# Forming the products of gathered vectors and direction components on ScalarE instead of VectorE, in the fourth layer of a graph network

## The chip, the cores and the metric

The kernel runs on one core of a Trainium2 chip. The metric is the device time of one execution, in microseconds (us). Its engines here are TensorE (PE; its weight loads are shown apart, as PEld), VectorE (DVE), ScalarE (ACT), GpSimd (POOL) and SyncE (SP).

## The reference

Four graph layers act on 12,500 nodes with 32 features and 212,500 edges that are sorted by destination; each layer works on `h = relu(layernorm(x))` and adds its result to `x`. Only the fourth, layer 3, is touched. Cut to what matters, with the constant factors left out:

```python
src, dst = edge_index
R = relu(edge_weight[:, None] @ w1 + b1) @ w2 + b2     # per edge: 384 = 6 blocks of 8 x 8 weights
Y = spherical_harmonics(edge_attr_3)                   # from the unit direction r, 3 components
F = h[src]                       # per edge: 8 scalars F0 (8) and 8 vectors F1 (8 x 3)
# per edge, over the harmonics of order 0, 1, 2, the sums of
#   R[u, v] * F0[v],  R[u, v] * (F1[v] . r),  R[u, v] * F0[v] * r,
#   R[u, v] * F1[v],  R[u, v] * (F1[v] x r),  R[u, v] * (F1[v] . r) * r
# give a message of 8 scalars and 8 vectors (32 numbers)
out = zeros(...).at[dst].add(msg)
```

The dot products and cross products need all nine products of a vector's three components with the three components of r.

## The kernel before, in words

Edges lie 128 to a tile, one edge to a partition. A unit is TJ = 4 tiles (512 edges), a body is BU = 4 units, and there are 104 bodies, so 416 units. `flow` writes out the first two bodies and loops over the others. Each engine has a program of its own for a unit, and `staged` orders its stages, each with a lag: a stage with lag 1 works, in iteration u, on unit u - 1. Here an iteration is what one engine does between two starts of its unit. The engines meet only through semaphores; `wait_units(eng, sem, i, u, back)` waits until the semaphore's unit u - back is done. The order in which an engine takes its stages is the order written in the tuple given to `staged`. Each engine has two programs; the one that runs here is `narrow`, with windows of W = 64 nodes (the shapes 128x64 of L1844 in the rows show it).

For a unit u of layer 3:

- SP loads the edge weights (L1798) and, for every second unit, the indices of a later gather (L525).
- POOL gathers the source rows of h, one indirect DMA to a tile (L1814), into `rows`, which holds four units. Before that it waits for `spread` and for `f_r_done` of the unit four back (L1810, L1811).
- ACT, in one iteration: `spreads` (lag 1): three copies, of the 8 scalars into `f_d` (L1833), of the vectors with their order of axes turned into `f_x` (L1834), and of the directions from `by_edge`, seen as `r3`, into `r` (L1835). It waits for the gather, for `prods` and for `msg_done`, each of two units back. Then `hidden` (lag 0): the hidden layer `hid` (L1825). Then `hot` (lag 2): the one-hot matrices of the destinations, four activations (L1844) and, after a wait on its own `away_done`, one more (L1849).
- PE, in one iteration: `weights` (lag 0): the 384 weights of each edge, per tile (L1870), once `prods` says that DVE has used that tile's bank. `window_sums` (lag 1): sums over the edges of a destination (L1883, L1884, L1886), once `hots` and `msg_done` allow. `fold_outputs` (lag 2, L1904).
- DVE, in one iteration, in this order: `sum_b` (lag 1, L1970), `f_by_r` (lag 0, L1930), `direct` (lag 1, L1977, gives `msg_done`), `cross` (lag 0, two subtractions, L1938 and L1940), `dot` (lag 0, L1945), `reduce` (lag 2, L1994), `add` (lag 3, L2005), `products` (lag 0: L1957 twice and L1961 four times, gives `prods`).

`f_by_r` forms all nine products per vector for the four tiles in one DVE instruction, with both inputs broadcast, into `f_r`, of which there is one copy. `cross` takes differences of two of the nine, `dot` sums three of them; both write the halves of `f_x` and `f_d` that ACT's copies leave free.

Of the kernel before, what the change touches and what calls it, by code (L numbers as in the profile page):

```python
# [28 lines left out]
ALU = mybir.AluOpType  # L29
# [3 lines left out]
P = 128  # L33
# [7 lines left out]
TJ = 4  # L41
# [53 lines left out]
def wait_units(eng, sem, i, u, back=0, per=1, bu=BU):  # L95


    w = before(i, u, back, bu)
    if w is not None:
        eng.wait_ge(sem, (w[0] * bu + w[1] + 1) * per)  # L100
# [12 lines left out]
def staged(stages, bu=BU):  # L113

    def unit(i, u):
        for f, lag in stages:
            if before(i, u, lag, bu) is not None:
                f(*before(i, u, lag, bu))

    def drain(i, u):  # L120
        for f, lag in stages:
            if lag > u:
                f(*before(i, u, lag, bu))
    return unit, drain


def build(nc, A, out):
    with ExitStack() as ctx:
# [6 lines left out]
        def local(own, name, shape, dt=F32):  # L135

            n_sem[0] += 1
            return own.enter_context(nc.sbuf_tensor(f"{name}_{n_sem[0]}", shape, dt))
# [1631 lines left out]
        with ExitStack() as own:  # L1770
# [8 lines left out]
            f_x = local(own, "f_x", [P, 2, TJ, 3, 16])  # L1779
            one = local(own, "one", [P, 1])  # L1780
            halves = local(own, "halves", [P, W])
            f_r = local(own, "f_r", [P, TJ, 8, 9])
            prod = big[:, 0:2 * TJ * 640].rearrange("p (s j c) -> p s j c", s=2, j=TJ)
            b_sum = local(own, "b_sum", [P, TJ, 8])
            msg = local(own, "msg", [P, 2, TJ, 24])
# [7 lines left out]
            with nc.Block() as block:  # L1793
# [11 lines left out]
                @block.gpsimd  # L1805
                def _(pool):
                    def unit(i, u):
                        if u % 2 == 0:
                            pool.wait_ge(idx_in[u // 2], 16 * (i + 1))
                        wait_units(pool, spread, i, u, BU)  # L1810
                        wait_units(pool, f_r_done, i, u, BU)  # L1811
                        pool.sem_inc(may_gather, 1)
                        for j in range(TJ):
                            pool.indirect_dma_start(  # L1814
                                out=rows[:, u, j, :], out_offset=None, in_=h_table,
                                in_offset=bass.IndirectOffsetOnAxis(ap=idx[:, u // 2, (u % 2) * TJ + j:(u % 2) * TJ + j + 1],
                                                                    axis=0)).then_inc(gathered[u], 16)
                    flow(pool, unit)

                @block.scalar  # L1820
                def _(a):
                    def hidden(i, u):
                        wait_slot(a, dist_in, i, u)
                        wait_units(a, r_done, i, u, 2, TJ)
                        a.activation(hid[0:64, u % 2, :], dist[:, u % 2, :], ACT.Relu, bias=cols[0:64, 2:3],  # L1825
                                     scale=cols[0:64, 1:2]).then_inc(hid_done, 1)

                    def spreads(i, u):

                        wait_gathered(a, gathered, i, u)  # L1830
                        wait_units(a, prods, i, u, 2, TJ)
                        wait_units(a, msg_done, i, u, 2)
                        a.copy(f_d[:, u % 2, :, 0:8], rows[:, u, :, 0:8])  # L1833
                        a.copy(f_x[:, u % 2, :, :, 0:8], rows[:, u, :, 8:32].rearrange("p j (v o) -> p j o v", o=3))  # L1834
                        a.copy(r[:, u % 2], r3[:, bass.ds((i * BU + u) * TJ, TJ), :]).then_inc(spread, 1)  # L1835

                    def program(narrow):
                        width = W if narrow else P

                        def hot(i, u):  # L1840

                            wait_units(a, hots, i, u, 1)
                            for j in range(TJ):
                                last = a.activation(away[:, j, 0:width], iota[:, 0:width], ACT.Abs,  # L1844
                                                    bias=dst_rel[narrow][:, bass.ds((i * BU + u) * TJ + j, 1)], scale=-1.0)
                            last.then_inc(away_done, 1)
                            wait_units(a, away_done, i, u)
                            wait_units(a, summed, i, u, 2, adds(narrow))
                            a.activation(oh[:, u % 2, :, 0:width], away[:, :, 0:width], ACT.Relu, bias=one[:],  # L1849
                                         scale=-1.0).then_inc(hots, 1)  # L1850
                        unit, drain = staged(((spreads, 1), (hidden, 0), (hot, 2)))
                        flow(a, unit, tail=drain)
                    a.wait_ge(set_up, 1)
                    split(a, program)
# [59 lines left out]
                def _(v):  # L1914
# [7 lines left out]
                    def program(narrow):  # L1922
                        rounds = adds(narrow)

                        def f_by_r(i, u):

                            wait_units(v, spread, i, u)
                            wait_units(v, x_done, i, u, 1)
                            wait_units(v, dot_done, i, u, 1)
                            v.tensor_tensor(f_r[:].rearrange("p j v (o k) -> p j (v o) k", k=3),  # L1930
                                            rows[:, u, :, 8:32].unsqueeze(3).broadcast_to([P, TJ, 24, 3]),
                                            r[:, u % 2].unsqueeze(2).broadcast_to([P, TJ, 24, 3]), ALU.mult).then_inc(f_r_done, 1)

                        def cross(i, u):
                            wait_units(v, f_r_done, i, u)
                            wait_units(v, prods, i, u, 2, TJ)
                            x = f_x[:, u % 2, :, :, 8:16].rearrange("p j o v -> p j v o")
                            v.tensor_tensor(x[:, :, :, 0:2], f_r[:, :, :, 7:1:-5], f_r[:, :, :, 5:7],  # L1938
                                            ALU.subtract).then_inc(x_step, 1)
                            v.tensor_tensor(x[:, :, :, 2:3], f_r[:, :, :, 3:4], f_r[:, :, :, 1:2],  # L1940
                                            ALU.subtract).then_inc(x_done, 1)

                        def dot(i, u):
                            wait_units(v, f_r_done, i, u)
                            v.tensor_reduce(f_d[:, u % 2, :, 8:16], f_r[:, :, :, 0:9:4], AX_X, ALU.add).then_inc(dot_done, 1)  # L1945

                        def products(i, u):
                            wait_units(v, x_step, i, u)
                            wait_units(v, x_done, i, u)
                            wait_units(v, dot_done, i, u)  # L1950
                            wait_units(v, b_summed, i, u, 2)
                            wait_units(v, summed, i, u, 2, rounds)
                            cut = prod[:, u % 2]
                            for j in range(TJ):
                                if j % 2 == 0:
                                    v.wait_ge(r_done, (i * BU + u) * TJ + j + 2)
                                    v.tensor_tensor(cut[:, j:j + 2, 0:256].rearrange("p j (a v) -> p j a v", v=16),  # L1957
                                                    banks[:, j:j + 2, 0:256].rearrange("p j (a v) -> p j a v", v=16),
                                                    f_d[:, u % 2, j:j + 2, :].unsqueeze(2).broadcast_to([P, 2, 16, 16]),
                                                    ALU.mult)  # L1960
                                v.tensor_tensor(cut[:, j, 256:640].rearrange("p (u o v) -> p u o v", o=3, v=16),  # L1961
                                                ps[j][:, 256:384].rearrange("p (u v) -> p u v", v=16).unsqueeze(2).broadcast_to([P, 8, 3, 16]),
                                                f_x[:, u % 2, j].unsqueeze(1).broadcast_to([P, 8, 3, 16]),
                                                ALU.mult).then_inc(prods, 1)
# [44 lines left out]
                                reduce(i, u, j)  # L2009
                                add(i, u, j)  # L2010
                        if narrow:
                            unit, drain = staged(((sum_b, 1), (f_by_r, 0), (direct, 1), (cross, 0), (dot, 0),
                                                  (lambda i, u: reduce(i, u, 0), 2), (lambda i, u: add(i, u, 0), 3),
                                                  (products, 0)))
                        else:
                            unit, drain = staged(((sum_b, 1), (direct, 1), (f_by_r, 0), (cross, 0), (dot, 0), (all_rounds, 1),
                                                  (products, 0)))
                        flow(v, unit, tail=drain)
                    split(v, program)
# [56 lines left out]
```

## Time and profile before

| | |
|---|---|
| three runs | 9671.11, 9692.12, 9697.05 us; median 9692.12 us |
| profiled execution | 9692.32 us, its span 9690.5 us |
| busy over the span | PE 86%, PEld 41%, DVE 72%, ACT 22%, POOL 67% |
| mean granted TensorE clock | 0.938 |

Busy is the share of the span in which an engine executed; layers differ much in it, so the shares of the whole span say little of one layer. Layer 3 is the last quarter of the span.

### The profile page before, as it was taken

Reading aid. Unit: us, or ns where it says so; the run is one execution under the profiler, and the core shown is the slowest. Engines: PE = TensorE matmul, PEld = TensorE weight load, DVE = VectorE, ACT = ScalarE, POOL = GpSimd, SP = SyncE. Lnnn points to the kernel's source line nnn. Section 1 sums busy time; section 2 is a strip of 40 time slices with the busy share of each in tenths; the row PEclk is TensorE's granted clock in tenths of the full one; section 3 lists DMA queues with packets and bytes.
Section 4 is the critical chain, followed back from the end, with each engine's and each line's share of the span. In section 5 each row is a group of like instructions: output and inputs, shape, how many; then the busy total and the mean of one; then the engine's idle time right before and its main releaser. Section 6 shows DMA issues by size and latency. Waiting matters only on the chain. (4 is left out here: it accounts for less than half of the span.)

```text
span 9690.5 us, 184872 instructions
## 1 busy us (share of the span) xinstructions
PE 8338.6 (86%) x44922; PEld 3949.3 (41%) x45259; DVE 6950.4 (72%) x15891; ACT 2145.5 (22%) x5635; POOL 6494.0 (67%) x6446
## 2 busy tenths in 40 slices
PE   5889888885899999968999999766568999999998
PEld 3333333332444444444444444355523444444443
DVE  4666666666666666655555555689859999999998
ACT  1222222221000000001111111100024444444444
POOL 2777777774777777736777777577606666666665
PEclk9897888897999999979999999999969999999999
DMA  3222222223222222222333333322201111111111
GB/s 79 66 67 66 68 67 67 67 67 47 39 41 41 41 41 41 41 25 57 69 70 71 70 71 69 64 74 74 64 18 35 35 35 35 35 35 35 35 35 34
DMA packets 680818, 506.50 MB, mean 52 GB/s; under 512 B 376556, under 2 KB 519213, under 8 KB 680622
## 3 DMA queue, kind: packets, MB, share of 16 engines
q1 hardware_dynamic: 457710, 404.30, 15.7%
q0 software_dynamic: 192512, 99.64, 8.5%
q10 hardware_dynamic: 30528, 1.74, 0.2%
q8 instruction: 31, 0.51, 0.0%
q14 instruction: 37, 0.30, 0.0%
HBM read 436.89 MB, written 68.10 MB: 52 GB/s over the span
## 5 line engine op out<-in xcount | busy, mean ns | idle before, releaser
L1814 POOL DMA_INDIRECT rows<-h_table,idx x1664 | 1573.0, 945 | 807.8 <-issue 777.3
L508 POOL DMA_INDIRECT rows<-h_table,idx x1664 | 1643.9, 988 | 604.5 <-issue 491.9
L1315 POOL DMA_INDIRECT rows<-h_table,idx x1344 | 1354.6, 1008 | 633.9 <-issue 400.7
L946 POOL DMA_INDIRECT rows<-h_table,idx x1344 | 1385.0, 1030 | 516.1 <-issue 395.0
L1331 PE MATMUL banks<-big 128*128 128x512 bf16 x6132 | 1409.2, 380 | 83.4 <-DVE chosen L1445 55.8
L968 PE MATMUL banks<-big 128*128 128x512 bf16 x6131 | 1382.5, 380 | 26.7 <-issue 25.9
L1870 PE MATMUL banks<-w2m,hid 128*128 128x384 f32 x3328 | 1274.5, 513 | 81.0 <-ACT hid L1825 76.7
L1331 PEld LDWEIGHTS banks<-big 128*128 128x128 bf16 x6300 | 603.4, 98 | 878.6 <-issue 214.0
L1139 DVE SCALAR_TENSOR_TENSOR z<-zc 128x512 f32<-128x512 f32 x376 | 370.8, 986 | 710.1 <-ACT zc L1389 710.1
L968 PEld LDWEIGHTS banks<-big 128*128 128x128 bf16 x6300 | 597.6, 99 | 689.7 <-issue 4.5
L799 DVE TENSOR_TENSOR_SCAN run<-keep,run,banks 32x512 f32<-32x512 f32 x415 | 525.5, 1266 | 491.9 <-PE banks L714 490.8
L1961 DVE TENSOR_TENSOR big<-banks,f_x 128x384 f32<-128x384 f32 x1664 | 840.2, 546 | 0.0
L1870 PEld LDWEIGHTS banks<-w2m,hid 128*128 128x128 f32 x3328 | 563.8, 189 | 585.7 <-DVE big L1961 346.8
L1029 DVE TENSOR_SCALAR big<-code_row,group_code 128x512 bf16<-128x512 int16 x2100 | 626.1, 362 | 115.8 <-DMA code_row<-codes_dram 115.3
L1437 DVE TENSOR_SCALAR big<-code_row,group_code 128x512 bf16<-128x512 int16 x2100 | 639.4, 371 | 0.0
L1957 DVE TENSOR_TENSOR big<-banks,f_d 128x512 f32<-128x512 f32 x832 | 569.9, 685 | 24.1 <-PE banks L1870 0.9
L702 PE MATMUL banks<-feat,wzb 128*64 128x512 f32 x832 | 552.7, 752 | 8.7 <-issue 3.9
L1883 PE MATMUL banks<-big,h_nm 128*64 128x512 f32 x1664 | 452.4, 613 | 112.2 <-issue 66.2
L690 PE MATMUL banks<-ident,rows 128*32 128x128 f32 x1664 | 291.9, 305 | 297.3 <-DMA rows<-h_table,idx 296.9
L714 PE MATMUL banks<-hid,w2x 65*32 65x512 f32 x832 | 516.6, 707 | 0.0
L756 ACT ACTIVATE hid<-banks,cols 64x512 f32<-64x512 f32 x416 | 283.8, 682 | 892.9 <-PE banks L702 892.9
L481 PE MATMUL banks<-oh,z 128*64 128x64 f32 x3328 | 237.2, 225 | 269.0 <-DVE acc L495 264.6
(251 smaller groups left out, 11636.5 us busy)
## 6 DMA issues: line engine op xcount, KB each, us to landing
rows<-h_table,idx POOLq DMA_INDIRECT x6016, 2.4
dst_b<-in_dst_row SPq DMA_DIRECT2D x416, 128.0 KB
z<-z_dram SPq DMA_DIRECT2D x416, 128.0 KB, 2.6
dist<-in_dist SPq DMA_DIRECT2D x416, 128.0 KB
feat<-in_eaT SPq DMA_DIRECT2D x752, 64.0 KB
z_dram<-z SPq DMA_DIRECT2D x336, 128.0 KB
keep<-keep_dram SPq DMA_DIRECT2D x416, 64.0 KB
by_edge<-in_eaT SPq DMA_DIRECT2D x416, 64.0 KB, 1.9
```

What stands on the lines that cost most here:

```text
L508: pool.indirect_dma_start(out=rows_of(u, j), out_offset=None, in_=table, in_offset=bass.IndirectOffsetOnAxis(ap=idx[:, u // 2, (u % 2) * T ...
L702: last = pe.matmul(ps[2][0:64, :], wzb[:, u % 2, :], feat[:, u % 2, :], start=True, stop=True)
L946: pool.indirect_dma_start(out=rows[:, u, j, :], out_offset=None, in_=h1_table, in_offset=bass.IndirectOffsetOnAxis(ap=idx[:, u // 2, (u % ...
L968: last = pe.matmul(ps[5][:, :], table[:, k, g * P:(g + 1) * P], masks[:, g, :], start=(g == 0 and k == 0), stop=(g == GROUPS - 1 and k == 2))
L1029: last = v.tensor_scalar(masks[:, g, :], code_row[:], group_code[:, g:g + 1], None, ALU.is_equal)
L1315: pool.indirect_dma_start(out=rows[:, u // 2, j, u % 2, :], out_offset=None, in_=h_table, in_offset=bass.IndirectOffsetOnAxis(ap=idx[:, u ...
L1331: last = pe.matmul(ps[4][:, :], table[:, k, g * P:(g + 1) * P], masks[:, g, :], start=(g == 0 and k == 0), stop=(g == GROUPS - 1 and k == 2))
L1437: last = v.tensor_scalar(masks[:, g, :], code_row[:], group_code[:, g:g + 1], None, ALU.is_equal)
L1814: pool.indirect_dma_start(out=rows[:, u, j, :], out_offset=None, in_=h_table, in_offset=bass.IndirectOffsetOnAxis(ap=idx[:, u // 2, (u % 2 ...
L1870: pe.matmul(ps[j][:, 0:384], hid[:, u % 2, j * P:(j + 1) * P], w2m[:], start=True, stop=True).then_inc(r_done, 1)
L1957: v.tensor_tensor(cut[:, j:j + 2, 0:256].rearrange("p j (a v) -> p j a v", v=16), banks[:, j:j + 2, 0:256].rearrange("p j (a v) -> p j a v ...
L1961: v.tensor_tensor(cut[:, j, 256:640].rearrange("p (u o v) -> p u o v", o=3, v=16), ps[j][:, 256:384].rearrange("p (u v) -> p u v", v=16).u ...
```

## The change

`f_r` gets two copies and another layout. ACT fills it: in `spreads`, for each of the four tiles j and each component k, one activation multiplies the tile's 24 vector numbers by the k-th direction component of its edge, which is the instruction's scale, one number per partition. These twelve come ahead of the three copies; the copy of `r` moves ahead of the other two and signals `f_r_done`, and `spread` is signalled by the copy into `f_x`. ACT waits for two more semaphores, `dot_done` and `x_done` of two units back. DVE loses `f_by_r`; `cross` comes in its place, ahead of `direct`, and `dot` behind `direct`; `products` waits for `spread` as well. POOL no longer waits for `f_r_done`.

```diff
-            f_r = local(own, "f_r", [P, TJ, 8, 9])
+            f_r = local(own, "f_r", [P, 2, TJ, 24, 3])
...
                         wait_units(pool, spread, i, u, BU)
-                        wait_units(pool, f_r_done, i, u, BU)
...
                         wait_units(a, msg_done, i, u, 2)
+                        wait_units(a, dot_done, i, u, 2)
+                        wait_units(a, x_done, i, u, 2)
+                        for j in range(TJ):
+                            for k in range(3):
+                                a.activation(f_r[:, u % 2, j, :, k], rows[:, u, j, 8:32], ACT.Copy,
+                                             scale=r3[:, bass.ds((i * BU + u) * TJ + j, 1), k])
+                        a.copy(r[:, u % 2], r3[:, bass.ds((i * BU + u) * TJ, TJ), :]).then_inc(f_r_done, 1)
                         a.copy(f_d[:, u % 2, :, 0:8], rows[:, u, :, 0:8])
-                        a.copy(f_x[:, u % 2, :, :, 0:8], rows[:, u, :, 8:32].rearrange("p j (v o) -> p j o v", o=3))
-                        a.copy(r[:, u % 2], r3[:, bass.ds((i * BU + u) * TJ, TJ), :]).then_inc(spread, 1)
+                        a.copy(f_x[:, u % 2, :, :, 0:8], rows[:, u, :, 8:32].rearrange("p j (v o) -> p j o v", o=3)).then_inc(spread, 1)
...
-                        def f_by_r(i, u):
-
-                            wait_units(v, spread, i, u)
-                            wait_units(v, x_done, i, u, 1)
-                            wait_units(v, dot_done, i, u, 1)
-                            v.tensor_tensor(f_r[:].rearrange("p j v (o k) -> p j (v o) k", k=3),
-                                            rows[:, u, :, 8:32].unsqueeze(3).broadcast_to([P, TJ, 24, 3]),
-                                            r[:, u % 2].unsqueeze(2).broadcast_to([P, TJ, 24, 3]), ALU.mult).then_inc(f_r_done, 1)
...
                             x = f_x[:, u % 2, :, :, 8:16].rearrange("p j o v -> p j v o")
-                            v.tensor_tensor(x[:, :, :, 0:2], f_r[:, :, :, 7:1:-5], f_r[:, :, :, 5:7],
+                            by_r = f_r[:, u % 2].rearrange("p j (v o) k -> p j v (o k)", o=3)
+                            v.tensor_tensor(x[:, :, :, 0:2], by_r[:, :, :, 7:1:-5], by_r[:, :, :, 5:7],
                                             ALU.subtract).then_inc(x_step, 1)
...
                         def products(i, u):
+                            wait_units(v, spread, i, u)
                             wait_units(v, x_step, i, u)
...
-                            unit, drain = staged(((sum_b, 1), (f_by_r, 0), (direct, 1), (cross, 0), (dot, 0),
+                            unit, drain = staged(((sum_b, 1), (cross, 0), (direct, 1), (dot, 0),
                                                   (lambda i, u: reduce(i, u, 0), 2), (lambda i, u: add(i, u, 0), 3),
                                                   (products, 0)))
```

## Rows read from the trace of the kernel before

**Rows 1.** Busy time of each engine in stretches of the span.

```profile
core 0: us, PE busy (x) PEld busy (x) DVE busy (x) ACT busy (x) POOL busy (x), PEclk, DMA share, GB/s
...
7290.00:9660.00 2370.00, 2253.46 (x10796) 954.54 (x10796) 2319.95 (x5821) 1133.93 (x3743) 1568.74 (x1660) 1.00 0.16 35
```

**Rows 2.** Waits, 7290 to 9660 us: who waited for whom, us, times, longest.

```profile
ACT f_d L1833 <- DVE msg L1977: 1182.8, 408, 3.2
...
PE banks L1883 <- issue: 66.2, 307, 2.9
PE banks L1883 <- DVE msg L1977: 43.4, 101, 0.4
```

**Rows 3.** DVE in order of time, one iteration: start us, us, what.

```profile
8508.50 0.69 DVE L1970 TENSOR_REDUCE b_sum<-big 128x32 f32<-128x512 f32 x1
8509.11 0.45 DVE L1930 TENSOR_TENSOR f_r<-rows,r 128x288 f32<-128x288 f32 x1
8509.47 0.25 DVE L1977 TENSOR_TENSOR msg<-b_sum,r 128x96 f32<-128x96 f32 x1
8509.64 0.26 DVE L1938 TENSOR_TENSOR f_x<-f_r 128x64 f32<-128x64 f32 x1
8509.81 0.21 DVE L1940 TENSOR_TENSOR f_x<-f_r 128x32 f32<-128x32 f32 x1
8509.93 0.28 DVE L1945 TENSOR_REDUCE f_d<-f_r 128x32 f32<-128x96 f32 x1
8510.13 0.68 DVE L1994 TENSOR_REDUCE node_out<-banks 128x32 f32<-128x512 f32 x1
8510.73 0.20 DVE L2005 TENSOR_TENSOR acc<-acc,banks 32x64 f32 x1
8510.91 0.69 DVE L1957 TENSOR_TENSOR big<-banks,f_d 128x512 f32<-128x512 f32 x1
8511.52 1.01 DVE L1961 TENSOR_TENSOR big<-banks,f_x 128x384 f32<-128x384 f32 x2
8512.45 0.68 DVE L1957 TENSOR_TENSOR big<-banks,f_d 128x512 f32<-128x512 f32 x1
8513.05 1.01 DVE L1961 TENSOR_TENSOR big<-banks,f_x 128x384 f32<-128x384 f32 x2
8514.09 0.69 DVE L1970 TENSOR_REDUCE b_sum<-big 128x32 f32<-128x512 f32 x1
```

**Rows 4.** Line L1970 by source: durations min/median/max, first and last start.

```profile
L1970 DVE TENSOR_REDUCE b_sum<-big x416: 685/686/687, 7295.7 to 9657.6; 128x32 f32<-128x512 f32 x139
```

**Rows 5.** ACT in order of time, one iteration.

```profile
8509.81 0.22 ACT L1833 COPY f_d<-rows 128x32 f32<-128x32 f32 x1 [2.92 <-DVE msg L1977]
8509.94 0.32 ACT L1834 COPY f_x<-rows 128x96 f32<-128x96 f32 x1
8510.16 0.20 ACT L1835 COPY r<-by_edge 128x12 f32 x1
8510.26 0.81 ACT L1825 ACTIVATE hid<-dist,cols 64x512 f32<-64x512 f32 x1
8510.98 1.05 ACT L1844 ACTIVATE h_nm<-iota,dst_rel 128x64 f32<-128x64 f32 x4
8512.15 0.51 ACT L1849 ACTIVATE h_nm<-h_nm,one 128x256 f32<-128x256 f32 x1
```

**Rows 6.** ACT's groups: count, busy us, mean ns, idle before.

```profile
L1844 ACT ACTIVATE h_nm<-iota,dst_rel 128x64 f32<-128x64 f32 x1664 | 436.7, 333 | 0.0
L1834 ACT COPY f_x<-rows 128x96 f32<-128x96 f32 x416 | 133.5, 321 | 0.0
L1833 ACT COPY f_d<-rows 128x32 f32<-128x32 f32 x416 | 90.6, 218 | 1194.5 <-DVE msg L1977 1182.8 <-DMA rows<-h_table,idx 11.6
L1835 ACT COPY r<-by_edge 128x12 f32 x408 | 80.4, 197 | 0.0
L409 ACT ACTIVATE big<-big 128x98 f32<-128x98 f32 x4 | 1.1, 285 | 105.9 <-DVE big L400 105.9
L1173 ACT ACTIVATE cols<-cols 96x1 f32<-96x1 f32 x3 | 0.6, 203 | 12.9 <-DVE cols L1156 12.9
```

**Rows 7.** Register work of ACT's queue for L1844 (ACTq), ns.

```profile
L1844 ACTq FUSED_REGOPS  x68: 42/46/52, 8504.4 to 8595.8; - x68
```

**Rows 8.** PE in order of time, one iteration.

```profile
8508.81 0.81 PE L1870 MATMUL banks<-w2m,hid 128*128 128x384 f32 x2
8509.83 1.08 PE L1883 MATMUL banks<-big,h_nm 128*64 128x512 f32 x4 [0.21 <-issue]
...
8512.16 3.04 PE L1870 MATMUL banks<-w2m,hid 128*128 128x384 f32 x8
8515.42 1.08 PE L1883 MATMUL banks<-big,h_nm 128*64 128x512 f32 x4 [0.21 <-issue]
```

**Rows 9.** POOL in order of time, layer 3.

```profile
8510.33 0.94 POOL L1814 DMA_INDIRECT rows<-h_table,idx  x1 [1.02 <-issue]
8511.57 0.94 POOL L1814 DMA_INDIRECT rows<-h_table,idx  x1 [0.30 <-issue]
...
8514.07 0.94 POOL L1814 DMA_INDIRECT rows<-h_table,idx  x1 [0.30 <-issue]
8515.92 0.94 POOL L1814 DMA_INDIRECT rows<-h_table,idx  x1 [0.90 <-issue]
```

**Rows 10.** PE's group L1870: count, busy us, mean ns, idle before.

```profile
L1870 PE MATMUL banks<-w2m,hid 128*128 128x384 f32 x3324 | 1271.8, 513 | 4.3 <-DVE big L1961 3.1
```

More of the change, by code:

```diff
@@ L1937, in cross @@
                             x = f_x[:, u % 2, :, :, 8:16].rearrange("p j o v -> p j v o")
-                            v.tensor_tensor(x[:, :, :, 0:2], f_r[:, :, :, 7:1:-5], f_r[:, :, :, 5:7],
+                            by_r = f_r[:, u % 2].rearrange("p j (v o) k -> p j v (o k)", o=3)
+                            v.tensor_tensor(x[:, :, :, 0:2], by_r[:, :, :, 7:1:-5], by_r[:, :, :, 5:7],
                                             ALU.subtract).then_inc(x_step, 1)
-                            v.tensor_tensor(x[:, :, :, 2:3], f_r[:, :, :, 3:4], f_r[:, :, :, 1:2],
+                            v.tensor_tensor(x[:, :, :, 2:3], by_r[:, :, :, 3:4], by_r[:, :, :, 1:2],
                                             ALU.subtract).then_inc(x_done, 1)
@@ L1944, in dot @@
                             wait_units(v, f_r_done, i, u)
-                            v.tensor_reduce(f_d[:, u % 2, :, 8:16], f_r[:, :, :, 0:9:4], AX_X, ALU.add).then_inc(dot_done, 1)
+                            v.tensor_reduce(f_d[:, u % 2, :, 8:16], f_r[:, u % 2].rearrange("p j (v o) k -> p j v (o k)", o=3)[:, :, :, 0:9:4], AX_X, ALU.add).then_inc(dot_done, 1)
                         def products(i, u):
+                            wait_units(v, spread, i, u)
                             wait_units(v, x_step, i, u)
@@ L2015, in program @@
                         else:
-                            unit, drain = staged(((sum_b, 1), (direct, 1), (f_by_r, 0), (cross, 0), (dot, 0), (all_rounds, 1),
+                            unit, drain = staged(((sum_b, 1), (direct, 1), (cross, 0), (dot, 0), (all_rounds, 1),
                                                   (products, 0)))
```

## The prediction

> **What bounds the kernel now.** The change touches layer 3 alone, so the first view is the table of stretches. Layer 3 takes 2370 of the 9690.5 us, and in it DVE is busy 2320 us (98%), PE 2253 us (95%), POOL 1569 us (66%) and ACT 1134 us (48%); TensorE's granted clock is 1.00 throughout, its higher level [rows 1]. Two engines are nearly full, so I need the waits. The long one is ACT's: 1182.8 us over 408 units, or 2.90 us a unit, at the head of `spreads`, for `msg_done`. DVE is in no long wait; PE has 66 and 43 us of gaps at L1883, for `msg` by the second row, 0.26 us a unit over 416 [rows 2]. So DVE sets the pace, PE follows it closely, and ACT has time left.
>
> The period follows from `sum_b`, which starts 416 times from 7295.7 to 9657.6 us: 2361.9 / 415 = 5.69 us a unit [rows 4]. The unit shown takes 8514.09 - 8508.50 = 5.59 us, and in it each DVE instruction starts about 0.08 us before its predecessor's end, so durations add up to more than the period; I count from start to start. Two places are looser: `products` starts 0.18 us after `add`, where 0.20 - 0.08 = 0.12 would do, and `sum_b`, which waits for the last product, starts 1.04 us after the last pair of L1961, where the earlier pair has 0.93 to its successor [rows 3]. These are the queue's own steps (waits, registers), not work.
>
> **What DVE loses.** `f_by_r` (L1930) goes. It holds DVE from 8509.11 to the start of `direct` at 8509.47: 0.36 us a unit [rows 3]. The instructions left keep their shapes and strides: `cross` and `dot` read rows of nine products laid out as before. Does the new order open a hole? `direct` needs `sum_b`'s result, over which `f_by_r` used to lie: `sum_b` ends at 8509.19. Now the two subtractions lie between, (9.64 to 9.81) + (9.81 to 9.93) = 0.29 us, so `direct` starts at 9.11 + 0.29 = 9.40, 0.2 us after its input [rows 3]. No hole. `products` gets a seventh wait, for `spread`, at the very place where issue already shows; against it one stall of `cross` on the result of DVE's own instruction just ahead goes. An extra wait is bounded by 0 and by about 0.1 us (the 0.06 us that six waits and `add` leave uncovered, with one more such step, as an estimate); the stall that goes could give back up to that 0.06. I take +0.03. DVE's period: 5.69 - 0.36 + 0.03 = 5.36 us, with 5.27 and 5.43 as ends.
>
> **What ACT gains.** Its unit now runs from 8509.81 to 8512.66, 2.85 us [rows 5]; over all units it is 5.69 - 1194.5/412, or 2.79 us [rows 4, 6]. When one unit follows another with no gap, the usual overlap of 0.09 us comes off (L1833 has 0.22 us and its successor starts 0.13 after it [rows 5]): 2.70 us.
>
> Twelve activations of 128x24 with one number per partition as scale are added. No such form is in the trace. The nearest is L1844, 128x64 with one such number as bias: 333 ns each, and four in 1.05 us, so (1.05 - 0.33)/3 = 0.24 us from start to start [rows 5, 6]. Size: 98 elements against one take 285 against 203 ns, 0.85 ns an element [rows 6], so 24 instead of 64 take 40 x 0.85 = 34 ns off: 299 ns, and start to start 0.206. Strides: L1834 reads every third number and takes 321 ns for 96 elements, where 197 + 84 x 0.85 = 268 would follow from L1835; 53 ns / 96 = 0.55 ns an element [rows 6]. If writing every third number costs the same, 24 elements add 13 ns: 0.219. So the twelve cost 2.47 to 2.63 us, at most 12 x 0.24 = 2.88 if size brings nothing. The registers for their addresses are 0.046 us each in the queue [rows 7], under 0.206, and so hidden; the four of `hot` are too. The two new waits of `spreads` are on things DVE did an iteration before. They and the loop's branch stand while L1849 still runs; if they don't fit, I allow 0.05 us. ACT's unit: 2.70 + 2.47 (to 2.63) + 0 (to 0.05) = 5.17 to 5.38 us, against DVE's 5.36. I take 5.25: ACT goes from half idle to 98% and just doesn't decide.
>
> Weighed against this is the Trainium skill, "ScalarE: Activation LUTs", section "Rules for kernel authors", which budgets about 0.3 us and 0.83 ns an element for each activation with a pointer operand. Taken as a sum that would be 12 x 0.32 = 3.84 us and ACT's unit 6.54 us, the change slower by some 350 us; the 1.05 us for four activations speaks for the overlap instead [rows 5].
>
> **Is the handover late?** ACT starts `spreads` 0.09 us after `msg` ends (9.72 to 9.81) and would signal `f_r_done` 12 x 0.206 + 0.2 = 2.67 us later, 2.76 after `msg`. The `cross` that needs it comes, in the new order, 0.17 (`direct` to `dot`) + 0.20 + 0.60 + 0.18 + 0.61 + 0.93 + 0.60 + 1.04 + 0.60 = 4.93 us after `direct` starts, 4.68 after `msg` ends [rows 3]. So 1.9 us are left. `hidden` and `hot` come 2.5 us later in ACT's iteration. `hid` has over a period of lead. The one-hots are tight: L1849 ends 2.85 + 2.47 = 5.3 us after ACT's start, and PE wants them at the next `msg`, 5.36 later less the 0.09. PE may start some 0.1 us late, by the same amount each time, and that doesn't add up while ACT's unit is under the period.
>
> **PE and POOL.** PE needs 8512.16 - 8509.83 = 2.33 us for window sums and fold. The weights' eight matmuls take 3.04 us, by their modelled ends and with a wait for DVE in them [rows 8]; two take 0.81 us and one 0.51, so they start 0.30 apart, and eight need 8 x 0.30 = 2.4 [rows 8, 10]. That is 4.7 to 5.4 us: it fits under 5.36, but for the very upper end. PE's clock is at its higher level, and PE will pause less, not more. POOL needs 4 x 1.245 = 4.98 us (8510.33 to 8511.57 and so on) and then idles about 0.6 to 0.7 us more [rows 9]. It loses a wait, and `spread` now comes on ACT in the iteration before DVE's, no later than `f_r_done` did. So nothing here.
>
> **The sum.** (5.69 - 5.36) x 416 = 137 us off. At the layer's start the first vectors pass through the twelve activations before DVE can begin: + 2.5 us. Net -135 us, on the profiled execution's 9692.3 us, which is the median of the three runs to 0.2 us: **9557 us**. Its own range, by DVE's ends 5.27 and 5.43: 9520 to 9587.
>
> **The rivals.**
> ACT becomes the bound. For it: 5.25 against 5.36 is a margin of 0.11 us, or 9 ns for each of the twelve. Against: the rows give 0.206. At 0.22 to 0.24 us ACT's unit is 5.34 to 5.58, and the time 9548 to 9649 us, still faster. In the trace ACT would have no wait left, and PE would wait for `h_nm` of L1849.
>
> The twelve don't overlap, and the change is slower. The mechanism: each activation takes its scale from an address made in a register and doesn't begin until its predecessor is done. Place: ACT, start to start 0.30. Then 2.70 + 12 x 0.299 = 6.29 us a unit, + 0.60 x 416 = +250 and the start: 9945 us. It decides from 0.25 us each, (5.69 - 2.70)/12. For it: no activation here has a scale whose address changes. Against: L1844 takes its bias from such an address and overlaps, at 0.24 [rows 5]. DVE does the whole product in 0.45 us and ACT in 2.47 or more, which costs nothing only while ACT has its 2.9 us free.
> The Trainium skill, "ScalarE: Activation LUTs", section "Rules for kernel authors", says to use VectorE rather than ScalarE for a multiplication, and this rival is where that would be right.
>
> Nothing comes of it. PE's real need is near its modelled 5.4 to 5.6 us and takes DVE's place (its idle time is 0.26 us a unit), or the extra wait and holes eat the 0.36. Period 5.6 to 5.7: 9660 to 9695. For it: PE's 95%. Against: PE's gaps at L1883 are followed by waits for DVE within the weights too, so its busy share includes waiting.
>
> **How the numbers follow.** About 0.3%, 29 us, is what a measurement of this kernel can tell from no change. Chances: my forecast 0.60; ACT the bound but under the old period 0.20; nothing comes of it 0.07; slower 0.13. The range reaches from 9520, DVE's lower end, up to ACT at 0.24 us, 9645, and leaves out the last two. Faster 0.79, same 0.07, slower 0.14.
>
> **What would show it.** `sum_b`'s period at 5.36 us; DVE without L1930 and still without long waits; the twelve activations in about 2.5 us, each near 300 ns; ACT's wait for `msg` fallen from 2.90 to about 0.1 to 0.2 us a unit; layer 3 some 135 us shorter, the layers before it unchanged. I am wrong if the activations start over 0.22 us apart, if PE waits for L1849, or if `products` starts much more than 0.2 us after `add`.

## The result, and the profile after

The changed kernel takes 9549.32 us (median of four runs, 9540.69 to 9554.91) against 9692.37 us: ratio 0.9854, with a 95% interval of 0.9842 to 0.9867. The forecast was 9557 us. The profiled execution's span is 9546.7 us. A single execution below, one of run e6 with 17308 us at a mean granted clock of 0.553, stands apart from all others, whose clock is 0.93 to 0.94, and is left out of e6's ratio.

The table of stretches, as [rows 1], now with a stretch that ends inside the shorter layer 3:

```profile
core 0: us, PE busy (x) PEld busy (x) DVE busy (x) ACT busy (x) POOL busy (x), PEclk, DMA share, GB/s
0.00:2900.00 2900.00, 2352.62 (x12933) 1038.43 (x12977) 1836.06 (x3493) 654.90 (x1298) 2016.21 (x2021) 0.87 0.30 62
2900.00:7290.00 4390.00, 3719.66 (x21085) 1949.59 (x21377) 2791.42 (x6572) 359.05 (x610) 2907.57 (x2770) 0.95 0.27 55
7290.00:9500.00 2210.00, 2142.32 (x10716) 958.16 (x10717) 2151.27 (x5360) 2128.78 (x8673) 1564.71 (x1656) 1.00 0.18 37
```

In layer 3 ACT's busy time went from 48% to 96%; DVE stands at 97% (98% before), PE at 97% (95% before), and TensorE's granted clock at 1.00. `sum_b`, by source, gives the period (the mean time from one unit to the next), as [rows 4] did (columns: durations in ns, first and last start):

```profile
L1968 DVE TENSOR_REDUCE b_sum<-big x416: 685/686/689, 7293.1 to 9515.5; 128x32 f32<-128x512 f32 x139
```

(9515.5 - 7293.1) / 415 = 5.355 us a unit, where it was 5.691. Over 415 periods that is 139 of the 144 us by which the span shrank. The first `sum_b` starts 2.6 us earlier than before; in the traces below that start lies anywhere from 7284.9 to 7306.1 us, so the 2.5 us that the twelve activations were to cost at the layer's start can't be read from it.

One iteration of DVE, to be laid beside [rows 3]:

```profile
8503.43 0.69 DVE L1968 TENSOR_REDUCE b_sum<-big 128x32 f32<-128x512 f32 x1
8504.03 0.26 DVE L1935 TENSOR_TENSOR f_x<-f_r 128x64 f32<-128x64 f32 x1
8504.20 0.21 DVE L1937 TENSOR_TENSOR f_x<-f_r 128x32 f32<-128x32 f32 x1
8504.32 0.25 DVE L1975 TENSOR_TENSOR msg<-b_sum,r 128x96 f32<-128x96 f32 x1
8504.49 0.28 DVE L1942 TENSOR_REDUCE f_d<-f_r 128x32 f32<-128x96 f32 x1
8504.68 0.68 DVE L1992 TENSOR_REDUCE node_out<-banks 128x32 f32<-128x512 f32 x1
8505.28 0.20 DVE L2003 TENSOR_TENSOR acc<-acc,banks 32x64 f32 x1
8505.52 0.69 DVE L1955 TENSOR_TENSOR big<-banks,f_d 128x512 f32<-128x512 f32 x1
```

`f_by_r` is gone, `reduce` starts 1.25 us after `sum_b` where it took 1.63. But `products` starts 0.24 us after `add`, where it was 0.18 in the unit of [rows 3]. Not every unit is alike: over some 320 to 350 units of each trace this distance is 0.245 us in the mean before and 0.285 after, about 0.40 in a quarter of them. And an iteration of ACT, beside [rows 5]:

```profile
8510.23 2.58 ACT L1836 ACTIVATE f_r<-rows,by_edge 128x24 f32<-128x24 f32 x12
8512.71 0.18 ACT L1838 COPY r<-by_edge 128x12 f32 x1
8512.80 0.21 ACT L1839 COPY f_d<-rows 128x32 f32<-128x32 f32 x1
8512.92 0.31 ACT L1840 COPY f_x<-rows 128x96 f32<-128x96 f32 x1
8513.14 0.81 ACT L1824 ACTIVATE hid<-dist,cols 64x512 f32<-64x512 f32 x1
8513.86 1.05 ACT L1849 ACTIVATE h_nm<-iota,dst_rel 128x64 f32<-128x64 f32 x4
8514.94 0.51 ACT L1854 ACTIVATE h_nm<-h_nm,one 128x256 f32<-128x256 f32 x1
```

The twelve take 2.58 us. One lasts 313 ns in the mean, so they start (2.58 - 0.31)/11 = 0.206 us apart, the figure forecast, though each is 14 ns longer than the 299 of the forecast. The waits, as [rows 2]:

```profile
POOL rows L1813 <- ACT f_x L1840: 120.7, 166, 0.8
PE banks L1888 <- ACT h_nm L1854: 65.5, 203, 0.4
ACT f_r L1836 <- DVE f_d L1942: 51.6, 197, 0.3
```

ACT's 1182.8 us of waiting are down to 51.6, or 0.12 us a unit. PE now waits for ACT's one-hots, 0.16 us a unit, and POOL for `spread`. That leaves a question which this one profile cannot settle: with DVE, PE and ACT all at 96 to 97% and about half of ACT's units starting without a wait, which of them sets the 5.355 us?

### The profile page after: what moved, and what is told of

Its sections match the earlier page's. It is cut to its first block and busy times, and to the rows that moved or that the text cites. A ratio compares the mean times of both kernels' runs of the same rounds, so it can differ in the third digit from the quotient of the medians.

```text
span 9546.7 us, 194341 instructions
## 1 busy us (share of the span) xinstructions
PE 8241.6 (86%) x44922; PEld 3963.5 (42%) x45259; DVE 6801.2 (71%) x15475; ACT 3154.8 (33%) x10627; POOL 6488.5 (68%) x6446
## 5 line engine op out<-in xcount | busy, mean ns | idle before, releaser
L1875 PE MATMUL banks<-w2m,hid 128*128 128x384 f32 x3328 | 1189.0, 500 | 81.0 <-ACT hid L1824 76.8
L1836 ACT ACTIVATE f_r<-rows,by_edge 128x24 f32<-128x24 f32 x4992 | 1073.2, 313 | 62.8 <-DVE f_d L1942 51.6
L1875 PEld LDWEIGHTS banks<-w2m,hid 128*128 128x128 f32 x3328 | 594.5, 190 | 458.6 <-ACT hid L1824 76.9
L1007 ACT COPY turn_rows<-banks 128x128 f32<-128x128 f32 x84 | 22.3, 266 | 1834.4 <-PE banks L977 1834.4
```

The lines of the kernel that those rows point to most:

```text
L1836: a.activation(f_r[:, u % 2, j, :, k], rows[:, u, j, 8:32], ACT.Copy, scale=r3[:, bass.ds((i * BU + u) * TJ + j, 1), k])
L1875: pe.matmul(ps[j][:, 0:384], hid[:, u % 2, j * P:(j + 1) * P], w2m[:], start=True, stop=True).then_inc(r_done, 1)
```

## The experiments

The theory at first: DVE sets the pace, ACT has about 0.11 us to spare, and DVE's added wait costs something in its queue (the instructions of waits, register steps and loads that stand between those that compute). The rival: ACT already sets the pace. All ratios are against a "before" run on the same chip beside them (medians 9685.6 to 9694.5 us). e1, e8, e10 and e12 leave out part of the computation, and e7 puts its products in other places, so these five show costs and not usable kernels.

**Less and more work on ACT.** Three kernels from the one after: nine activations a unit, thirteen, and fifteen.

```diff
 e1:
-                        for j in range(TJ):
+                        for j in range(TJ - 1):
 e2 (range(1)) and e3 (range(3)), behind the twelve:
+                        for k in range(3):
+                            a.activation(spare[:, u % 2, k], rows[:, u, 0, 8:32], ACT.Copy,
+                                         scale=r3[:, bass.ds((i * BU + u) * TJ, 1), k])
```

> The kernel after, with nine activations a unit in place of twelve: the fourth tile's products are left out (its part of f_r is set to zero once at the start). ACT's unit falls from 5.24 to 4.62 us. Theory (DVE sets the pace at 5.36 us a unit, ACT has 0.11 us to spare): no change from the kernel after, 9549 us within 10 us; PE's wait for L1854 goes. Rival (ACT sets the pace already, since more than a quarter of its units begin without a gap and PE waits for its one-hots): the period falls towards what DVE's instructions alone need, 5.25 us or less, and the time to 9505 us or less.

> The kernel after, with one more activation of the same form a unit, into a tile that nobody reads. Theory (0.11 us of slack on ACT): 0.11 us are absorbed, then 5.24 + 0.21 = 5.45 us a unit, +39 us: 9588 us. Rival (ACT sets the pace already): the whole 0.206 x 416 = 86 us: 9635 us. If ACT had over 0.21 us to spare: 9549 us.

> The kernel after, with three more activations a unit, into a tile that nobody reads. Theory: ACT's unit 5.24 + 0.62 = 5.86 us, + 0.50 x 416 = 210 us: 9759 us, slower than the kernel before by 0.7%. Rival (ACT sets the pace already): + 0.62 x 416 = 257 us: 9806 us.

Measured: 9544.2 us (ratio 0.9851, 0.9829 to 0.9872), 9580.5 us (0.9883, 0.9861 to 0.9905) and 9747.5 us (1.0058, 1.0036 to 1.0080). Their `sum_b`:

```profile
L1969 DVE TENSOR_REDUCE b_sum<-big x416: 686/686/689, 7284.9 to 9507.9; 128x32 f32<-128x512 f32 x139
```

```profile
L1972 DVE TENSOR_REDUCE b_sum<-big x416: 686/686/689, 7297.2 to 9550.7; 128x32 f32<-128x512 f32 x139
```

```profile
L1972 DVE TENSOR_REDUCE b_sum<-big x416: 686/686/689, 7295.3 to 9718.7; 128x32 f32<-128x512 f32 x139
```

The periods are 5.357, 5.430 and 5.840 us. Taking 0.62 us of work off ACT brings nothing: the rival falls. From 13 to 15 the period grows by 0.410 us, 0.205 for each activation, so there ACT does set the pace, and DVE now waits for it at `cross` in most units of e3:

```profile
DVE f_x L1939 <- ACT r L1842: 161.5, 312, 9.1
```

Going back one step from 13 gives what ACT needs for twelve: 5.225 us, 0.13 under the period. With fifteen the change is slower than the kernel before; the price of one activation was right, and the sign of the whole hung on a margin of 0.47 us, or a little over two activations, against the old period.

**The added wait.** DVE waits for `spread` at `cross`, in place of `f_r_done`, and no longer at `products`.

```diff
                         def cross(i, u):
-                            wait_units(v, f_r_done, i, u)
+                            wait_units(v, spread, i, u)
...
                         def products(i, u):
-                            wait_units(v, spread, i, u)
```

> The kernel after, but DVE waits for spread ahead of cross, in place of f_r_done (spread is signalled last on ACT and so stands for both), and products has one wait less. Theory (the added wait lies in DVE's queue between add and products and costs 0.05 to 0.1 us a unit): products starts 0.15 to 0.20 us after add, and the time falls by 20 to 40 us to 9510 to 9530 us. Rival (that step is hidden, or ACT sets the pace): 9549 us within 8 us.

Measured: 9524.4 us (0.9827, 0.9809 to 0.9846).

```profile
8504.70 0.68 DVE L1991 TENSOR_REDUCE node_out<-banks 128x32 f32<-128x512 f32 x1
8505.30 0.20 DVE L2002 TENSOR_TENSOR acc<-acc,banks 32x64 f32 x1
8505.48 0.69 DVE L1954 TENSOR_TENSOR big<-banks,f_d 128x512 f32<-128x512 f32 x1
```

`products` follows `add` by 0.18 us in the unit shown, by 0.215 in the mean of 350 units where it was 0.285, and the period is 5.289 us: the wait cost 0.066 us a unit, 25 us in the time. Only DVE's program was touched, so PE does not set the pace of the kernel after either.

**The same, with two edits more.**

```diff
-                            wait_units(v, b_summed, i, u, 2)
                             wait_units(v, summed, i, u, 2, rounds)
...
-                        wait_units(a, msg_done, i, u, 2)
                         wait_units(a, dot_done, i, u, 2)
...
+                        wait_units(a, msg_done, i, u, 2)
+                        a.copy(f_d[:, u % 2, :, 0:8], rows[:, u, :, 0:8])
                         a.copy(r[:, u % 2], r3[:, bass.ds((i * BU + u) * TJ, TJ), :]).then_inc(f_r_done, 1)
-                        a.copy(f_d[:, u % 2, :, 0:8], rows[:, u, :, 0:8])
```

> e4 with two more edits: products drops its wait for b_summed of two units back (the wait for summed, which PE signals only after it, stands for it), and ACT waits for msg_done only ahead of the copy of r, behind the twelve activations and the copy of f_d. Theory: the waits left start products about 0.12 us after add in place of 0.18, 0.06 us a unit, down to 5.23 us, where ACT's own need (5.22 us, from the runs with 13 and 15 activations) stands: 9524 - 25 = 9499 us. Rival 1 (PE, already at 97%, is the next bound near 5.29 us): 9524 us within 8 us. Rival 2 (the queue pairs waits, so that dropping one of an even number saves nothing): 9524 us, with products still 0.18 us after add.

Measured: 9509.2 us (0.9816, 0.9803 to 0.9830), period 5.259 us, 15 us less than e4 where 25 were expected: `products` mostly comes 0.14 to 0.16 us after `add`, not 0.12. No run separates the two edits, but the trace says where the time went: the mean from `add` to `products` fell from 0.215 to 0.188 us, which is nearly all of the 0.030 us of the period, and that is the place of the wait that DVE lost.

**The multiplication back on DVE, the rest of the change kept.** DVE's instruction is back in its old place, with the old order of `direct` and `cross`, and writes the two copies of `f_r`; the twelve activations and the two waits that came with them are out. The two copies, the later signal of `spread` and the wait for it in `products` stay.

```diff
-                        for j in range(TJ):
-                            for k in range(3):
-                                a.activation(f_r[:, u % 2, j, :, k], ...)
...
+                            v.tensor_tensor(f_r[:, u % 2],
+                                            rows[:, u, :, 8:32].unsqueeze(3).broadcast_to([P, TJ, 24, 3]),
+                                            r[:, u % 2].unsqueeze(2).broadcast_to([P, TJ, 24, 3]), ALU.mult).then_inc(f_r_done, 1)
...
-                            unit, drain = staged(((sum_b, 1), (cross, 0), (direct, 1), (dot, 0),
+                            unit, drain = staged(((sum_b, 1), (f_by_r, 0), (direct, 1), (cross, 0), (dot, 0),
```

> The kernel after with the multiplication put back on DVE (one instruction a unit, into the two copies of f_r, in the place it had before) and the twelve activations taken out; POOL waits for f_r_done again. The rest of the change stays: two copies of f_r, spread signalled by the copy into f_x, the wait for spread in products. Theory (the gain is DVE's 0.36 us alone and the added wait costs 0.07): 5.69 + 0.07 = 5.76 us a unit, 9692 + 28 = 9720 us. Rival (two copies and the new signals bring part of the gain): below 9692 us.

Measured: 9718.6 us (median of all ten executions, 9716.9 without the one of 17308 us; ratio 1.0028, 1.0018 to 1.0038), period 5.77 us. So the second copy and the signals bring nothing by themselves; they cost 0.08 us a unit, and 0.07 of it lies between `add` and `products` (0.316 us in the mean, 0.245 before), where the added wait is.

**Neighbouring numbers.** The activations write 24 numbers in a row, so the products stand in other places of `f_r`.

```diff
-                                a.activation(f_r[:, u % 2, j, :, k], rows[:, u, j, 8:32], ACT.Copy,
+                                a.activation(f_r[:, u % 2, j].rearrange("p v k -> p (v k)")[:, k * 24:(k + 1) * 24], rows[:, u, j, 8:32], ACT.Copy,
```

> The kernel after with the activations writing 24 neighbouring numbers in place of every third (the products stand in other places of f_r, which changes values, not work). Theory: 313 ns for one falls to about 300 ns, but from start to start it stays 0.206 us, and the period at 5.36 us: 9549 us. Rival: the activations start closer together too, ACT's unit gets shorter by up to 0.16 us; the time stays all the same if DVE sets the pace.

Measured: 9545.9 us (0.9858, 0.9843 to 0.9874), period 5.355 us. The grouped view (mean ns behind the busy time) and one iteration:

```profile
L1836 ACT ACTIVATE f_r<-rows,by_edge 128x24 f32<-128x24 f32 x4736 | 1013.4, 300 | 55.4 <-DVE f_d L1942 49.7 <-issue 0.9
...
8502.34 2.57 ACT L1836 ACTIVATE f_r<-rows,by_edge 128x24 f32<-128x24 f32 x12
```

300 ns in place of 313, and still (2.57 - 0.30)/11 = 0.206 us apart. The stride lengthens the tail of an activation, not the distance to the next one.

**What comes next after ACT and DVE's arithmetic.** e4 with nine activations and without `dot`; the waits for `dot_done` go with it, one on ACT and one in `products`.

```diff
-                            unit, drain = staged(((sum_b, 1), (cross, 0), (direct, 1), (dot, 0),
+                            unit, drain = staged(((sum_b, 1), (cross, 0), (direct, 1),
```

> e4 with nine activations a unit (the fourth tile's products left out) and without dot (its half of f_d is set to zero once): ACT needs 4.60 us, DVE 5.29 - 0.19 = 5.10 us or less. It asks what PE needs. Theory (PE needs 5.05 us, counted from start to start): 5.10 us a unit, 9524 - 0.19 x 416 = 9445 us. Rival (PE needs what its modelled ends say, 5.2 to 5.3 us): 9490 to 9524 us.

Measured: 9521.4 us (0.9829, 0.9814 to 0.9844), period 5.284 us: nothing gained over e4. By the numbers the rival, that PE needs it, seemed to have won. But DVE in that run:

```profile
8500.53 0.69 DVE L1967 TENSOR_REDUCE b_sum<-big 128x32 f32<-128x512 f32 x1
8501.13 0.26 DVE L1936 TENSOR_TENSOR f_x<-f_r 128x64 f32<-128x64 f32 x1
8501.30 0.20 DVE L1938 TENSOR_TENSOR f_x<-f_r 128x32 f32<-128x32 f32 x1
8501.43 0.25 DVE L1974 TENSOR_TENSOR msg<-b_sum,r 128x96 f32<-128x96 f32 x1
8501.60 0.68 DVE L1991 TENSOR_REDUCE node_out<-banks 128x32 f32<-128x512 f32 x1
8502.25 0.21 DVE L2002 TENSOR_TENSOR acc<-acc,banks 32x64 f32 x1
8502.54 0.69 DVE L1954 TENSOR_TENSOR big<-banks,f_d 128x512 f32<-128x512 f32 x1
...
L1997 DVEq FUSED_REGOPS  x2: 64/127/190, 8501.4 to 8501.8; - x2
L1997 DVEq TENSOR_LOAD <-first x1: 305/305/305, 8501.4 to 8501.4; - x1
L1997 DVEq SEQ_ASSERT  x1: 23/23/23, 8502.0 to 8502.0; - x1
```

`reduce` starts right behind `direct`, 1.07 us after `sum_b` in place of 1.25; then `add` is 0.65 us behind it and `products` another 0.29, and the gain is used up: `sum_b` to `products` is 2.08 us in the mean of some 350 units, and in e4 2.09. The last three rows are DVE's queue (DVEq) at the line of `value_load`, which fetches the node number for the address of `add`. The load starts only at 8501.4, when `direct` starts, and its steps take till 8502.0; then the queue still has the waits of `add` and of `products` before it, and `products` starts 1.1 us after the load began. That gives a third theory, which e8's expectation did not have: **the queue between `direct` and `products`** sets the pace. The test is to move the load to the head of the iteration, where the queue has nothing to do while DVE works off the products.

```diff
+                        def load_node(i, u):
+                            node[0] = v.value_load(first[0:1, bass.ds((i * BU + u) * TJ, 1)], min_val=0, max_val=N)
...
-                            unit, drain = staged(((sum_b, 1), (cross, 0),
+                            unit, drain = staged(((load_node, 3), (sum_b, 1), (cross, 0),
```

It was made in e4 (e9), in e8 (e10), in e5 (e11), and in e11 with nine activations (e12). e11 is the fastest kernel here that keeps the complete computation.

> e4 with one edit on DVE: the node number that add needs as an address (value_load) is loaded at the head of the iteration, ahead of sum_b, instead of between reduce and add. Theory from e8 (between direct and products DVE's queue, not its arithmetic, decides: the load, its register steps and the waits take 1.1 us from the load on): products follows add by 0.12 us, the period falls from 5.29 to 5.22 us, where ACT's need stands too: 9524 - 27 = 9497 us. Rival (the period is PE's): 9524 us within 8 us.

> e8 (nine activations, no dot) with the node number loaded at the head of the iteration. Theory (e8 gained nothing because the queue kept the place of the work left out): now the 0.19 us of dot and the 0.07 us of the queue both go, 5.28 - 0.26 = 5.02 us, or PE's own 5.1 us if that is more: 9521 - 0.18 x 416 = 9446 us. Rival (PE set the pace in e8): 9521 us within 8 us.

> e5 with the node number loaded at the head of the iteration; complete computation. Theory: DVE alone would need 5.20 us or less, ACT needs 5.22: 9509 - 0.04 x 416 = 9493 us, and ACT starts nearly every unit without a gap. Rival (nothing left in the queue after e5's edits): 9509 us within 8 us.

> e11 with nine activations a unit (the fourth tile's products left out). If ACT is the bound in e11, the period falls below e11's, to what DVE or PE needs, 5.15 to 5.20 us and 9465 to 9485 us; if DVE or PE is, the time is e11's within 8 us.

Measured: e9 9496.8 us (0.9799, 0.9786 to 0.9813), period 5.225; e10 9458.6 us (0.9760, 0.9745 to 0.9775), 5.131; **e11 9490.0 us (0.9790, 0.9777 to 0.9804)**, 5.211; e12 9477.1 us (0.9777, 0.9762 to 0.9792), 5.179. DVE in e9:

```profile
8504.32 0.67 DVE L1991 TENSOR_REDUCE node_out<-banks 128x32 f32<-128x512 f32 x1
8504.92 0.20 DVE L2008 TENSOR_TENSOR acc<-acc,banks 32x64 f32 x1
8505.04 0.67 DVE L1954 TENSOR_TENSOR big<-banks,f_d 128x512 f32<-128x512 f32 x1
```

`products` follows at 0.12 us, with nothing between. One edit of the queue gives back 28 us in e9 and 63 us in e10, without a change to any instruction that computes. In e9 ACT already takes over: `cross` starts 0.647 us after `sum_b` in the mean, where it was 0.603 in the kernel after. In e11 ACT waits for no other engine at the head of a unit but 5.1 us in the start-up; the rest is its own issue:

```profile
L1835 ACT ACTIVATE f_r<-rows,by_edge 128x24 f32<-128x24 f32 x4953 | 1061.9, 313 | 26.6 <-issue 21.5 <-DMA rows<-h_table,idx 5.1
```

Its 5.211 us are within 0.02 us of what e2 and e3 gave for ACT, and e12, with ACT relieved, is 13 us shorter: ACT is the bound of e11. What e12 comes to, 5.179 us, is DVE's program without its queue: there `products` follows `add` by 0.128 us in the mean and DVE waits for other engines 8.7 us in all, 7.6 of it at the layer's start. And e10 points to PE's own need. PE is busy for 2140 of 2150 us:

```profile
7290.00:9440.00 2150.00, 2140.33 (x10869) 973.62 (x10868) 2089.96 (x4995) 1901.85 (x7487) 1572.42 (x1660) 1.00 0.17 38
```

In e10 PE's matmuls in the loop wait for another engine under 2 us in all, and `products`, with one wait less than in e9, comes 0.25 us after `add` in the mean instead of 0.128. DVE is held there by something outside its queue, and what it needs there are the weights from PE. No run makes PE's work lighter, so this is read from the trace and not tested.

So in this layer the limits lie close together: DVE with its queue 5.36 in the kernel after, ACT 5.22, DVE without the steps of its queue 5.18, PE about 5.13 us a unit.

## Why the prediction was right

**DVE set the pace before and after.** Forecast 5.36 us a unit, measured 5.355. e1 shows that it is not ACT, and e4, in which only DVE's waits change, that it is DVE's program and not PE. The gain is the 0.36 us of `f_by_r`: with that instruction back on DVE (e6), there is none. What the prediction did not see is that DVE's pace is partly its queue's: it called the 0.18 us before `products` steps of the queue, rightly, but took DVE otherwise for the sum of its instructions. Had the change removed something from behind `direct`, such as `dot`, the same sum would have promised 0.19 us and, by e8, nothing would have come.

**The extra wait.** +0.03 us was the net taken, with 0 to 0.1 for the wait and up to 0.06 back for the stall of `cross` that went. The net is 5.355 - (5.691 - 0.366) = 0.03; the wait alone is 0.066 (e4), so about 0.036 came back. The net was right and its parts were not: little of what came back is the stall of `cross`. In the means of the traces, `direct` to its successor fell from 0.179 to 0.169 us, 0.01 for the stall. The larger part, 0.03, came back between `add` and `products`: with the added wait taken out again (e4) that distance is 0.215 us, where the kernel before had 0.245. Why the new order lets `products` start that much sooner, no run shows. One of the signs named for an error, `products` much more than 0.2 us after `add`, came true in a quarter of the units, with 0.40 us. It was a weak sign, as the mean was 0.245 before the change already and is 0.285 after it; the 0.18 of [rows 3] was a quick unit.

**ACT.** 5.25 us was taken from 5.17 to 5.38; the runs give 5.21 to 5.22. The 0.206 us from start to start was right, by taking the nearest activation and subtracting for size. The stride was the open part: the 13 ns from L1834, a read, showed up in the duration of a write, to the nanosecond, but not in the distance (e7), so the upper value of 0.219 was never in play. That a read and a write cost the same to the nanosecond is in part luck. The Trainium skill ("Perfetto Trace Analysis", section "DVE / Act Engine Instruction (TENSOR_ADD, Activation, etc)") says that a reported duration ends with the write's acknowledgement, while the next instruction may begin its prefetch before that; e7 agrees, 13 ns more at the end and none between starts.

**The rivals.** That the twelve don't overlap is refuted by the rows. That ACT becomes the bound was 0.13 us away: one more activation and it is so (e2). For 0.22 us each the prediction names a time of 9548, but ACT's 5.34 would then lie under DVE's 5.36, so the time would still be DVE's 9557. The slower outcome needed 0.25 us each, and e3 reaches the same total by number, 15 x 0.206 = 3.1 us, and is slower.

**The handover** was not late in the kernel after: behind the layer's first unit DVE waits 0.5 us in all at the first `cross`. At that first unit it waits 8.7 us, where `f_by_r` of the kernel before waited 6.5; the + 2.5 us of the sum is about that difference. **PE** was put at 4.7 to 5.4 us and is at 5.13, by e10. The lower end took 0.30 us for each of the weights' matmuls from a pair of them; in e10 eight take 2.85 us, (2.85 - 0.51)/7 = 0.33 from start to start. Another sign named for an error was badly chosen: PE does wait for the one-hots (L1854, formerly L1849), 0.16 us a unit, and the same text had forecast 0.1. It costs nothing: in e1 PE's matmuls wait for them only 1.1 us in all, and the period is the same. POOL now waits for `spread`, 120.7 us in all, where "nothing here" was said. That part of the prediction was wrong: before, POOL waited 0.6 us in all for another engine, and `spread` now comes behind the twelve activations. It costs no time either, as far as e1 shows: there the wait is down to 69 us, and the period has not changed.

## What to carry to other kernels

Work that moves to a half idle engine is worth what it frees on the engine that sets the pace, as long as the new total stays under the new period; count it from start to start, per unit, and compare it with the period that the change itself will make. When one engine looks full, look also at its queue: each wait or register step between two instructions can be the real chain, and then removing arithmetic there gains nothing while moving a load or a wait out of that stretch does. An engine that is 96% busy, or one that is waited for, need not be the bound; taking some work off it is the quick test. A distance of 0.1 or 0.2 us should be read as a mean over many units, as single units differ by that much.

## What the runs showed of the hardware

- Twelve activations of 128x24 with a scale from an address in a register start 0.206 us apart, at durations of 313 ns (writing every third number) or 300 ns (neighbours).
- The register steps for their addresses (46 ns each in the median, in ACT's queue) did not add to that distance: from thirteen to fifteen activations, with ACT the bound, each one more cost 0.205 us.
- Writing every third number made an activation 13 ns longer and put the next one no later (e7).
- A further wait in DVE's queue cost 0.066 us a unit (e4). In e8 a load of one register, 0.31 us, with its steps and the waits behind it held `products` back until 1.1 us after the load's start; with the load ahead of `sum_b` (e9), `products` followed `add` by 0.12 us.
